# The first operation of a code sum as a scalar_tensor_tensor with a broadcast column

**Profiler page.** How to read it: one execution, slowest core, us unless ns; L and a number is a source line. 1 busy time by engine, 2 the same in 40 slices (tenths; PEclk the granted TensorE clock), 3 DMA queues, 4 the chain that set the end, 5 groups by cost and what they waited for, 6 DMA issues and landing times.

```text
span 313.5 us, 4603 instructions
## 1 busy us (share of the span) xinstructions
PE 292.9 (93%) x1412; PEld 246.4 (79%) x1412; DVE 251.2 (80%) x419; ACT 176.4 (56%) x297; POOL 114.5 (37%) x105
## 2 busy tenths in 40 slices
PE   1395989999999999999999999999999999999996
PEld 1283878788788878888888888888888888888885
DVE  6899999999999999999996946928838649559341
ACT  3898999999999698586143413413505323234100
POOL 0899989899899957332000000000000000000000
PEclk9999899999999999999999999999999999999999
DMA  6964210110114000053037091380450640821202
GB/s 189 371 224 158 69 35 9 62 33 33 35 36 168 0 2 0 0 166 104 0 85 254 1 311 24 86 249 0 140 195 0 206 129 0 293 42 53 83 33 101
DMA packets 13475, 31.17 MB, mean 99 GB/s; under 512 B 2322, under 2 KB 7954, under 8 KB 12434
## 3 DMA queue, kind: packets, MB, share of 16 engines
q1 hardware_dynamic: 13458, 30.98, 31.1%
HBM read 22.58 MB, written 8.39 MB: 99 GB/s over the span
## 4 chain that ended last, share of the span: by engine, by line
PE 79%; DVE 10%; ACT 6%; issue 4%; DMA 1%; SPq 0%; DVEq 0%; ACTq 0%
PE acc L1374 13%; PE acc L1495 11%; PE acc L1494 11%; PE acc L1493 11%; PE acc L1382 6%; DVE q_ps L1022 6%; PE q_ps L1493 5%; PE q_ps L1494 5%; PE q_ps L1495 5%; PE ps_u L1480 5%; ACT mask L682 3%; PE acc L1499 2%; ACT b_raw L698 1%; PE ps_d L1341 1%; DVE q_ps L1017 1%
## 5 line engine op out<-in xcount | busy, mean ns | idle before, releaser
L1022 DVE SCALAR_TENSOR_TENSOR q_ps<-mask,dcb,q_ps 128x512 f32<-128x512 uint8 x96 | 71.6, 745 | 3.7 <-ACT mask L682 1.9
L682 ACT ACTIVATE mask<-norm,negbrk 128x512 uint8<-128x512 f32 x96 | 62.5, 719 | 1.3 <-DVE norm L995 1.1
L1374 PE MATMUL acc<-w_hi,weff_hi 128*128 128x512 f32 x96 | 37.6, 392 | 0.4 <-ACT b_raw L698 0.4
L1374 PE MATMUL acc<-w_lo,weff_hi 128*128 128x512 f32 x96 | 37.5, 391 | 0.0
L1382 PE MATMUL acc<-w_hi,weff_lo 128*128 128x512 f32 x128 | 32.1, 392 | 0.6 <-POOL weff_lo L557 0.6
L857 ACT ACTIVATE p_hl<-ps_u 128x256 fp32r<-128x256 f32 x8 | 3.1, 382 | 44.2 <-PE ps_u L1480 44.2
L1382 PEld LDWEIGHTS acc<-w_hi,weff_lo 128*128 128x128 f32 x128 | 23.2, 188 | 5.3 <-POOL weff_lo L557 1.1
L823 ACT ACTIVATE s_hi<-s_whole 128x1024 fp32r<-128x1024 f32 x8 | 8.5, 1063 | 32.5 <-DVE s_whole L1139 32.5
L557 POOL TENSOR_TENSOR weff_lo<-quan,weff_hi 128x256 fp32r<-128x256 f32 x32 | 24.1, 769 | 7.2 <-ACT weff_hi L691 7.1
L1341 PE MATMUL ps_d<-a_hi,b_hl 128*128 128x256 f32 x32 | 10.4, 343 | 15.7 <-DVE a_lo L929 6.0
L1493 PE MATMUL acc<-t_hi,s_hi 128*128 128x512 f32 x64 | 24.9, 389 | 0.0
(11 more groups left out here) (181 smaller groups left out, 818.5 us busy)
## 6 DMA issues: line engine op xcount, KB each, us to landing
x_raw<-xT SPq DMA_DIRECT2D x8, 1024.0 KB, 5.8
y_out<-y SPq DMA_DIRECT2D x14, 512.0 KB, 2.9
stage<-w SPq DMA_DIRECT2D x8, 512.0 KB, 5.7
b_raw<-lora_b SPq DMA_DIRECT2D x64, 64.0 KB, 3.5
wraw<-weight SPq DMA_DIRECT2D x14, 256.0 KB, 3.0
y_out<-y SPq DMA_DIRECT2D x3, 256.0 KB, 2.0
stage<-weight SPq DMA_DIRECT2D x2, 256.0 KB, 5.9
stage<-lora_a SPq DMA_DIRECT2D x8, 64.0 KB, 2.7
```

Of the source, the lines that this page charges most:

```text
L682: a.activation(mask[:, k % 2, i, :], norm[:, k % NN, :], ACT.Sign, bias=negbrk[:, i + 1:i + 2]).then_inc(mask_ready, 1)
L1022: v.scalar_tensor_tensor(out=bank, in0=mask[:, k % 2, n - 1, :], scalar=dcb[:, n:n + 1], in1=bank, op0=ALU.mult, op1=ALU.add).then_inc(sel ...
L1374: t_.matmul(acc[2 * i + h][:], weff_hi[:, k % 3, t, i * P:(i + 1) * P], w[:, j * OP + t, h * HB:(h + 1) * HB], start=j == 0 and n == 0 and ...
```

**Old kernel.**

| what | value |
|---|---|
| median of 3 runs | 316.17 us (315.29 to 316.18) |
| profiled execution, its own time | 315.28 us |
| profiled span | 313.5 us |
| TensorE busy | 292.9 us (93%) |
| VectorE busy | 251.2 us (80%) |
| ScalarE busy | 176.4 us (56%) |
| GpSimd busy | 114.5 us (37%) |
| chain that ended last | TensorE 79%, VectorE 10%, ScalarE 6%, issue 4% |

**Task.**

```python
# layer 0: quantised weight, shared by all tokens
lora_delta = lora_B @ lora_A * 0.5
cb = codebook / clip(max(abs(codebook)), 1e-8)             # 8 codes
normalized = (weight + lora_delta) / exp(scale_log)        # by groups of 128 columns
idx = searchsorted((cb[:-1] + cb[1:]) * 0.5, normalized, side='left')
w = (cb[idx] - normalized) + normalized
x = x + x @ (w * scale + lora_delta).T                     # x: (8, 256, 1024)
# layer 1: x = x + x @ W + (x @ A[adapter]) @ B[adapter]
```

**Patch.** The comparison and the multiplication stay. Before, one tensor_scalar reads the normalised weight and takes the threshold and the increment as columns of one number per partition. After, a scalar_tensor_tensor takes the threshold as such a column, and the increment comes as its second tensor: the same column read 512 times, with a step of zero. Both are in SBUF; the output is the same PSUM bank. The waits and signals are the same, and the operation runs 16 times.

```diff
                 if n == 0:
                     norm_wait(dve, k)
                     if k >= 2:
                         weff_wait(dve, k - 2)
-                    v.tensor_scalar(bank, norm[:, k % NN, :], brk[:, 0:1], dcb[:, 0:1], ALU.is_gt,
-                                    ALU.mult).then_inc(selected, 1)
+                    v.scalar_tensor_tensor(out=bank, in0=norm[:, k % NN, :], scalar=brk[:, 0:1],
+                                           in1=dcb[:, 0:1].broadcast_to([P, SE]), op0=ALU.is_gt,
+                                           op1=ALU.mult).then_inc(selected, 1)
```

**Effect.** The kernel now needs 1.2% more time.

The kernel takes 319.37 us (median; 319.24 to 319.70) against 315.90 us for the kernel before: a measured ratio of 1.012, 95% interval 1.0109 to 1.0132. The forecast was 0.2 to 0.3 us faster, too little to see.

A forecast was written before the change was run, and what follows sets the result against it. VectorE and ScalarE were taken to bound the kernel up to about 55 us, TensorE after. Of 0.96 us less VectorE work, about 0.36 us lies before 55 us, some swallowed: 0.2 to 0.3 us gain, 315.9 us (315.0 to 316.9).

The forecast's parts named there:

- The operation's own length: First operation of each of 16 code sums on VectorE: 806 ns would become 747 ns, some 62 ns saved per column.
- the saving of under 1 us of VectorE's work: VectorE loses 16 x 0.06 = 0.96 us of work, about 0.36 us before 55 us; expected gain 0.2 to 0.3 us.
- the strongest way to the other side: VectorE's two SBUF operands and GpSimd hinder each other, 0.7 us at 16 places: 317.5 us; slower by over 0.3%, chance 0.14.
- an eighth of it: Of the 11 us that VectorE and GpSimd might hinder each other, an eighth rests on the path, giving 317.5 us.
- the one on slack: TensorE busy 20.00 us of 20 from 60 us: VectorE's gains there end in slack; only sums starting by about 55 us matter.

**Why the prediction was wrong.**

The forecast was 315.9 us (315.0 to 316.9), a gain of 0.2 to 0.3 us; the kernel took 319.37 us.

**The cause of the 3.8 us** is that the new operation reads two tensors from SBUF while GpSimd works on tensors in SBUF, and the two engines then hold each other up. After the change the 16 operations took 1064 ns on average in place of 806, up to 2265, and GpSimd's own, untouched operations took 5.1 us more in sum. With the operation kept in its new form but its first tensor taken from PSUM, all 16 took 750 to 760 ns and the kernel was at 0.9998 of the time before. The Trainium skill, page "SBUF — State Buffer", section "Who interferes with whom", says that a VectorE instruction with two inputs in SBUF contends with a GpSimd instruction that reads SBUF, and calls the pair of ports that the two engines share an exclusive lock. The trace agrees: the operation that began at 48.43 us under a GpSimd subtraction ended 0.55 us after it, at 2.27 us length, and the GpSimd operation behind it took 1.19 us in place of 0.74. That only GpSimd's reads matter, no run here shows.

**The operation's own length was right.** The forecast took some 62 ns for each operand that is a column per partition, nothing for reading one number many times, and came to 747 ns. The shortest measured is 746 ns. That the saving of under 1 us of VectorE's work is too little to see was also right: the run with the collision removed has it, and its time is that of before within the spread. But every row from which the length was taken is of an operation with one of its two tensors in PSUM, and the new form has both in SBUF; the rows couldn't show the collision.

**The collision was named, and its size was close; its price was not.** The forecast had it as the strongest way to the other side, with 0.7 us at 16 places, 11 us in all. Measured: GpSimd was busy for 5.1 us more, and VectorE for 4.2 us more, which is 5.0 us of stalls (17.0 us in place of 16 x 0.75) less the saving. The step that failed is the one that let an eighth of it come to rest on the path, for 317.5 us, and gave a slowdown a chance of 0.14; the eighth was taken from no row. About two fifths did, 3.8 of 9.3 us.

**The step behind that is the one on slack.** From a TensorE that is busy in all of the 20 us from 60 us it was concluded that what VectorE gains there ends in slack, and that only the sums up to 55 us can move the end. That holds for a gain. For a loss the question is how far ahead of TensorE the others are. What TensorE takes from GpSimd are the low parts, the remainders of the weights after rounding, and at three of the steps behind 60 us these were ready only 0.3 to 1.5 us early: those of step 12 were done at 112.82 us, and TensorE started on them at 113.16. After the change they were done at 117.07 us, and TensorE, which had stood still for 1.3 us, started at 117.10. The same stretch of 20 us that showed TensorE busy for 20.00 showed VectorE at 19.90 and GpSimd at 19.53, three engines with next to no room. With the new form only in the steps from 54.9 us on, in the supposed slack, the kernel already took 1.0076 of the time before, some two thirds of the loss.

**Neither engine's delay alone, as far as it was tried, makes the loss.** Extra work in the old kernel cost 0.47% on VectorE alone (4.0 us more busy time, the size of the change's), 0.26% on GpSimd alone (3.7 us, against 5.1 in the change), and 0.95% on both at once, with busy times like those after the change (4.0 and 5.5 us more). Scaled to 5.5 us, GpSimd's share would be 0.39%, an estimate, and the two shares then add up to 0.86%, inside the interval of 0.78 to 1.12%: the costs add, and whether the two losses together cost more than their sum isn't shown. Part of an addition is caught by the waits of its own engine: on GpSimd 3.0 us of 5.0 us went into the time in which it waited for the high parts. Of the 1.2% about 0.25% is left unexplained by even loss; the unevenness of the stalls is a guess at it.

**What to carry to other kernels.**

Before an operand is moved from a per-partition column to a tensor, count the tensors that a VectorE instruction then reads from SBUF: with one in PSUM it ran at 750 ns here, with both in SBUF at 1064 on average, beside a busy GpSimd. Look in the trace of before for an operation that already reads two and runs beside GpSimd: here one of a usual 680 ns took 1784, and it would have given the size of a stall. Read slack for a loss not off a busy bottleneck, but off the distance between when its inputs are ready and when it takes them. And price a collision on both of its engines.

**What was new of the hardware.**

An operand that is a column per partition seems to cost VectorE some 60 ns: 806 ns with two (tensor_scalar), 745 to 752 with one, 682 with a constant, all at 128x512. These are different operations, and no run changed the column alone. Such columns didn't bring the collision in: with two of them and one tensor in SBUF, the old operation took 802 to 814 ns in all 16 places, beside the same GpSimd work. It came when one of the two columns was read 512 times as a tensor. And the collision is not a mild slowing: an operation of 746 ns took 2265, while with one of its tensors in PSUM, under the same pair of GpSimd operations, it took 750.
